# Spreading a linear-attention layer's values by DMA, and summing its states in TensorE column groups

## The diff under test

The values come out of their projection with channels on partitions. A DMA writes them to an HBM buffer, and two more read each row back to eight partitions; the transposes and ScalarE's spreading copies are gone. After each scan VectorE computes bonus * (key * value) + state in one pass, and GpSimd multiplies the result by r, so the separate bonus product is gone. The sums over key rows are eight matmuls that write four 32-partition groups of PSUM, followed by a copy and two transposes. The mixes read only their own 32 rows, alternately from row groups 0 and 2, into two banks. The schedule, the filler matmuls of the prologue (`FILL`, now with many more entries) and the order of some slots are also altered, and five weight loads are issued from ScalarE's queue in place of SyncE's.

```diff
+FILL = {('pro0', 'xT'): 11, ('pro0', 'mixin'): 10, ('pro0', 'mix0'): 8, ...
+            def replicate_v(c):
+                sp.wait_ge(v_s, c + 1)
+                sp.wait_ge(kv_s, 4 * c)
+                sp.dma_start(v_rows.rearrange("t h d n -> (h d) t n"), vT[:, :, :]).then_inc(v_out, 16)
+                sp.wait_ge(v_out, 16 * (c + 1))
+                for t in range(ET):
+                    src = v_rows[t].rearrange("h d n -> h (d n)")[:, None, :].to_broadcast([HT, SD, SD * T])
+                    sp.dma_start(vrep[:, t, :, :].rearrange("p d n -> p (d n)"), src).then_inc(vrep_in[t], 16)
...
             def receive(c, n):
-                pool.tensor_tensor(kv[:, n, :, :], states[:, t, d, 0:T], r, ALU.mult).then_inc(rs_s, 1)
+                pool.tensor_tensor(kv[:, n, :, :], kv[:, n, :, :], r, ALU.mult).then_inc(rs_s, 1)
...
             def value_gate(section, c):
-                act.wait_ge(v_s, c + 1)
-                for n in range(4):
-                    dst, src = spread_v(n)
-                    act.activation(dst, src, ACT.Copy).then_inc(vrep_s, 1)
+            def summed_states(section, c):
+                ps, free = l0_scratch(section, c, "red")
+                act.activation(yh[:, :, :], ps[:, 0:2 * T].rearrange("p (d n) -> p d n", d=2), ACT.Copy).then_inc(free, 1)
...
             def key_value(section, c, n):
-                dve.tensor_tensor(kv[:, n, :, :], ps[:, :].rearrange("p (d n) -> p d n", d=4), k,
-                                  ALU.mult).then_inc(free, 1)
+                dve.tensor_tensor(kv[:, n, :, :], vrep[:, t, dh * 4:dh * 4 + 4, :], k, ALU.mult).then_inc(kv_s, 1)
             def scans(c, n):
+                dve.wait_ge(scan_s, 4 * c + n + 1)
+                dve.scalar_tensor_tensor(kv[:, n, :, :], kv[:, n, :, :], col("bonus", t), states[:, t, d, 0:T],
+                                         ALU.mult, ALU.add).then_inc(bs_s, 1)
...
             def group_norm(section, c):
-                dve.tensor_tensor(heads(tmp), heads(v_sb[:, :]), spread(ps[:, E:E + H0]), ALU.mult).then_inc(gn_s, 1)
-                dve.tensor_tensor(att[:, :], ps[:, 0:E], tmp, ALU.add).then_inc(free, 1)
...
+                elif name == "mix0":
+                    read(section, b, "mixin")
+                    banks = [scratch(section, b, used) for used in ("mix0", "mix1")]
+                    for k in range(2):
+                        for t in range(ET):
+                            for n in range(2):
+                                g, r = MIX_ROWS[MIX_ORDER[MIX_USES[n][1][k]]]
+                                rows = slice(r * XM, (r + 1) * XM)
+                                last = pe.matmul(banks[n][:, (k * ET + t) * T:(k * ET + t + 1) * T],
+                                                 w2_sb[rows, g, t * P:(t + 1) * P], xxx[rows, g, :], start=True, stop=True)
...
-                    for d in range(4):
-                        last = pe.transpose(ps[:, d * T:(d + 1) * T], vrep[:, n, d, :], ident[:, :])
+                elif name == "red":
+                    for t in range(ET):
+                        pe.wait_ge(rs_s, 4 * c + 2 * t + 2)
+                        for g in range(4):
+                            last = pe.matmul(ps[g * 2 * HT:(g + 1) * 2 * HT, 0:2 * T],
+                                             head_ones[:, (1 - t) * HT:(3 - t) * HT],
+                                             kv[:, 2 * t:2 * t + 2, g, :], start=(t == 0), stop=(t == ET - 1))
-                            for d in range(dh * 4, dh * 4 + 4):
-                                last = pe.matmul(ps[:, t * P:(t + 1) * P], kv[:, n, d - dh * 4, :],
-                                                 select[:, :, SD - d:2 * SD - d], start=(d == 0), stop=(d == SD - 1))
+                elif name == "yh":
+                    for d in range(2):
+                        last = pe.transpose(ps[:, d * P:(d + 1) * P], yh[:, d, :], ident[:, :])
```

More of the change, by code:

```diff
@@ L39 @@
 SLOT_W, SLOT_K, SLOT_V, SLOT_R, SLOT_G = range(MIX)
+MIX_ROWS = {0: (0, 0), 1: (1, 0), 2: (0, 2), 3: (1, 2), 4: (1, 3)}
 MIX_USES = [("mix0", [0, 1]), ("mix1", [2, 3]), ("mix2", [4])]
@@ L73 @@
 HOLDS = {
-    "pro0": FRONT, "pro1": FRONT + BACK, "first": FRONT + BACK + L1_STAGES,
+    "pro0": FRONT, "pro1": FRONT + BACK + ["hi0", "lo0", "hi1", "lo1"], "first": FRONT + BACK + L1_STAGES,
     "loop": FRONT + BACK + L1_STAGES + LATE, "pre": BACK + L1_STAGES + LATE, "last": L1_STAGES + LATE, "tail": LATE,
 }
-FILL = {'xT': 9, 'mixin': 10, 'mix0': 5, 'dec1': 4, 'dec2': 3, 'vr0': 4, 'vr1': 2, 'vr2': 3, 'red': 4}
-SLOTS = {'pe': ['scores', 'a', 'project', 'turn', 'b', 'attend', 'c'], 'act': ['exp0', 'a', 'qk', 'exp1', 'b', 'turned', 'attended', 'c'], 'dve': ['max0', 'max1', 'a', 'qk', 'b', 'sums', 'turned', 'c'], 'pool': ['a', 'b', 'norm', 'c'], 'pe0': ['attend6', 'turn', 'project', 'start', 'attend7'], 'act0': ['turned', 'attend6', 'qk', 'start', 'attend7'], 'dve0': ['turned', 'qk', 'start']}
+FILL = {('pro0', 'xT'): 11, ('pro0', 'mixin'): 10, ('pro0', 'mix0'): 8, ('pro0', 'dec1'): 4, ('pro0', 'dec2'): 3, ('pro1', 'red'): 8, ('pro1', 'mixin'): 8, ('pro0', 'kv0'): 12, ('pro1', 'mix2'): 6, ('pro1', 'x2T'): 9, ('pro1', 'hrstd'): 5, ('pro1', 'kkrr'): 1, ('pro1', 'takex'): 16, ('pro0', 'vg'): 1, ('pro0', 'scan1'): 14, ('pro1', 'mix1'): 3, ('pro1', 'hi1'): 1, ('pro0', 'xhat'): 3, ('pro0', 'scan3'): 20, ('pro1', 'ffn'): 5, ('pro1', 'lo0'): 4, ('pro0', 'scan0'): 8, ('pro1', 'kv1'): 12, ('pro1', 'scan3'): 1, ('pro1', 'scan2'): 8, ('pro1', 'mix0'): 1, ('pro1', 'kv3'): 5, ('pro1', 'lo1'): 9, ('pro1', 'hi0'): 1, ('pro1', 'scan0'): 1, ('pro1', 'yh'): 1, ('pro0', 'kv1'): 5, ('pro1', 'ln1'): 2, ('pro0', 'takex'): 3}
@@ L81 @@
+SLOTS = {'pe': ['scores', 'a', 'project', 'turn', 'b', 'attend', 'c'], 'act': ['exp0', 'a', 'qk', 'exp1', 'b', 'turned', 'attended', 'c'], 'dve': ['max0', 'max1', 'a', 'qk', 'turned', 'b', 'sums', 'c'], 'pool': ['a', 'norm', 'b', 'c'], 'pe0': ['attend6', 'turn', 'project', 'start', 'attend7'], 'act0': ['turned', 'attend6', 'qk', 'start', 'attend7'], 'dve0': ['turned', 'start', 'qk']}
 SECTIONS = {
@@ L109, in rwkv_then_attention @@
                         wqkv, winj, wo1, out):
+    v_rows = nc.dram_tensor("v_rows", (ET, HT, SD, T), F32, kind="Internal").ap()
     plan = scratch_plan()
@@ L125, in rwkv_then_attention @@
         w1_sb = sb("w1_sb", [P, ET, MIX * XM])
[L126 to L129, removed]
+        w2_sb = sb("w2_sb", [P, 2, E])
+        dw1_sb = sb("dw1_sb", [P, ET, P])
+        dw2_sb = sb("dw2_sb", [P, E])
         wqk_sb = sb("wqk_sb", [P, 2, 2, 2 * HD])
@@ L135, in rwkv_then_attention @@
         ident = sb("ident", [P, P])
[L136 to L138 removed]
+        head_ones = sb("head_ones", [P, 3 * HT])
         minus_half = sb("minus_half", [P, H0])
@@ L155, in rwkv_then_attention @@
         xin = sb("xin", [P, ET, T])
-        bonus = sb("bonus", [P, ET, T])
         xhat2 = sb("xhat2", [P, E])
@@ L159, in rwkv_then_attention @@
         sx2 = sb("sx2", [P, ET, T])
-        xxx = sb("xxx", [P, T])
-        dtanh = xxx[0:XD, :]
-        xxx4 = sb("xxx4", [XM, T])
+        xxx = sb("xxx", [P, 2, T])
+        dtanh = sb("dtanh", [P, T])[:, :]
         x5 = sb("x5", [P, MIX, ET, T])
@@ L166, in rwkv_then_attention @@
         kr_sb = sb("kr_sb", [P, 2, ET, T])
-        v_sb = sb("v_sb", [P, E])
+        vT = sb("vT", [P, ET, T])
+        vrep = sb("vrep", [P, ET, SD, T])
         chain = sb("chain", [P, 4, 4, T + 1])
-        vrep = kv = chain[:, :, :, 1:T + 1]
+        kv = chain[:, :, :, 1:T + 1]
         g_sb = sb("g_sb", [P, ET, T])
@@ L174, in rwkv_then_attention @@
         states = sb("states", [P, ET, SD, T + 1])
-        bonus_v = sb("bonus_v", [P, E])
+        yh = sb("yh", [P, 2, T])
         att = sb("att", [P, E])
@@ L238, in rwkv_then_attention @@
         x5_s = sem("x5_s")
-        w_s, bonus_s, gate_s = sem("w_s"), sem("bonus_s"), sem("gate_s")
+        w_s, gate_s = sem("w_s"), sem("gate_s")
         s0_s = sem("s0_s")
         v_s = sem("v_s")
-        vrep_s = sem("vrep_s")
+        v_out = sem("v_out")
+        vrep_in = [sem(f"vrep_in{t}") for t in range(ET)]
+        kv_s = sem("kv_s")
+        bs_s = sem("bs_s")
+        yh_s = sem("yh_s")
         scan_s = sem("scan_s")
@@ L329, in _ @@
             sp.dma_start(w1_sb[:, :, :], maa_w1).then_inc(in_mix, 16)
[L330 to L336, removed]
+            for g in range(2):
+                sp.dma_start(w2_sb[:, g, :], maa_w2[g * XM:g * XM + P, :]).then_inc(in_mix, 16)
+            sp.dma_start(dw1_sb[:, :, 0:XD], decay_w1).then_inc(in_l0a, 16)
+            sp.dma_start(dw2_sb[0:XD, :], decay_w2).then_inc(in_l0a, 16)
             sp.dma_start(s0_all[:, :, :, :], state0).then_inc(in_state, 16)
@@ L341, in _ @@
             load_x(1)
[L342 to L346, removed]
             def load_u(b):
@@ L355, in store @@
                 sp.dma_start(out[b], o_sb[:, :]).then_inc(out_stored, 16)
+            replicate_v(0)
             load_u(1)
+            replicate_v(1)
```

(128 more changed lines are left out.)

50 lines of the change are left out of this document (16 added, 34 removed).

## The computation

```python
# layer 0, all float32
xn = ln(x); sx = shift(xn) - xn
xxx = tanh((xn + sx * maa_x) @ maa_w1).reshape(b, l, 5, 1, 32)
xxx = matmul(xxx, maa_w2).reshape(b, l, 5, E)              # five mixes, each over 32 rows
x5 = xn[:, :, None] + sx[:, :, None] * (maa_stack + xxx)
w = exp(-exp(time_decay + tanh(x5[1] @ decay_w1) @ decay_w2))
r, k, v, g = x5[3] @ Wr.T, x5[0] @ Wk.T, x5[2] @ Wv.T, silu(x5[4] @ Wg.T)
def step(s, rkvw):                                         # per token, per head: s is 8x8
    a = k_t[:, :, :, None] * v_t[:, :, None, :]
    out = einsum('bhk,bhkd->bhd', r_t, u * a + s)          # u: the bonus, one number per key channel
    return (a + w_t[:, :, :, None] * s, out)
att = group_norm(outs, groups of 8)
x = x + att * g @ Wo.T
x = x + sigmoid(xr @ Wr2.T) * (square(relu(xk @ Wk2.T)) @ Wv2.T)   # xk, xr from ln(x) and its shift
# layer 1: q, k, v = x and ctx through weights; softmax(q k / 8) v; Wo; + x; layer norm
```

## Baseline

| what | value |
|---|---|
| median of three runs | 595.93 us (594.73 to 598.01) |
| profiled execution: its time, its span | 596.38 us, 594.7 us |
| mean granted TensorE clock | 0.971 |
| busy over the span: TensorE / VectorE / ScalarE / GpSimd | 95% / 66% / 52% / 49% |
| granted clock by fortieths of the span, first ten (tenths of full speed) | 9 9 6 6 8 9 9 9 9 9 |
| DMA by fortieths, first four | 237, 420, 17, 1 GB/s |
| DMA from issue to landing | 128 KB (x): 2.2 us; 1,024 KB (l0w): 6.1 us; 2,048 KB (wqk): 11.1 and 16.7 us |

### Profiler output for the unedited kernel

How to read it: one execution, slowest core, us unless ns; L and a number is a source line. 1 busy time by engine, 2 the same in 40 slices (tenths; PEclk the granted TensorE clock), 3 DMA queues, 4 the chain that set the end, 5 groups by cost and what they waited for, 6 DMA issues and landing times.

```text
span 594.7 us, 12503 instructions
## 1 busy us (share of the span) xinstructions
PE 563.5 (95%) x4384; PEld 470.7 (79%) x4384; DVE 389.9 (66%) x900; ACT 311.1 (52%) x980; POOL 294.2 (49%) x319
## 2 busy tenths in 40 slices
PE   8768589999999999999999999999999999999995
PEld 7757488888888788888887788888888788878763
DVE  4464877767668667777668767777668746644552
ACT  1412335763567535862567535863567537655661
POOL 3362276265635665264635665274635653532351
PEclk9966899999999999999999999999999999999998
DMA  6900000000000000001000000000000000000000
GB/s 237 420 17 1 7 4 1 2 7 13 2 1 2 28 0 0 0 0 26 0 0 0 26 0 0 0 0 26 0 0 0 18 1 1 2 11 1 1 10 9
DMA packets 5900, 13.00 MB, mean 22 GB/s; under 512 B 784, under 2 KB 4464, under 8 KB 5104
## 3 DMA queue, kind: packets, MB, share of 16 engines
q1 hardware_dynamic: 5872, 12.62, 5.8%
HBM read 11.57 MB, written 1.05 MB: 21 GB/s over the span
## 4 chain that ended last, share of the span: by engine, by line
PE 75%; POOL 10%; issue 6%; DVE 6%; ACT 2%; POOLq 0%; DVEq 0%; ACTq 0%
PE qk_ps L1129 9%; PE s_ps L1155 8%; PE qk_ps L1130 8%; PE o_ps L1180 7%; PE t_ps L1168 7%; PE scr L1143 6%; POOL prob L470 6%; PE scr L1095 5%; PE scr L1189 5%; PE scr L1023 5%; PE scr L1055 4%; PE scr L1016 3%; PE scr L1083 2%; POOL chain L429 2%; PE o_ps L1263 2%
## 5 line engine op out<-in xcount | busy, mean ns | idle before, releaser
L470 POOL TENSOR_TENSOR prob<-prob,rden 128x512 f32<-128x512 f32 x128 | 136.4, 1087 | 129.5 <-DVE rden L871 129.5
L599 ACT ACTIVATE prob<-s_ps,nmax 128x256 f32<-128x256 f32 x256 | 119.4, 477 | 77.1 <-DVE nmax L863 77.1
L863 DVE TENSOR_REDUCE nmax<-s_ps 128x2 f32<-128x512 f32 x128 | 82.4, 686 | 43.9 <-PE s_ps L1155 43.9
L1129 PE MATMUL qk_ps<-z_sb,wqk_sb 128*128 128x128 f32 x512 | 103.9, 285 | 0.3 <-DVE z_sb L850 0.3
L1130 PE MATMUL qk_ps<-u_sb,wqk_sb 128*128 128x128 f32 x512 | 99.8, 277 | 0.0
L1129 PEld LDWEIGHTS qk_ps<-z_sb,wqk_sb 128*128 128x128 f32 x512 | 78.5, 193 | 5.5 <-issue 0.6
L1130 PEld LDWEIGHTS qk_ps<-u_sb,wqk_sb 128*128 128x128 f32 x512 | 78.6, 194 | 0.0
L429 POOL TENSOR_TENSOR chain<-states,kr_sb 128x512 f32<-128x512 f32 x32 | 41.5, 1302 | 69.8 <-DVE states L778 69.8
L856 DVE SCALAR_TENSOR_TENSOR q_lo<-qk_ps,cst,q_hi 128x256 fp32r<-128x256 f32 x64 | 30.8, 481 | 67.1 <-ACT k_hi L592 67.0
L1168 PE MATMUL t_ps<-ident,prob 128*128 128x128 f32 x512 | 68.6, 274 | 3.2 <-POOL prob L470 3.2
L1180 PE MATMUL o_ps<-probT,v_sb 128*64 128x256 f32 x512 | 69.4, 392 | 0.0
(11 more groups left out here) (141 smaller groups left out, 1082.2 us busy)
## 6 DMA issues: line engine op xcount, KB each, us to landing
l0w_sb<-in_l0w SPq DMA_DIRECT2D x2, 1024.0 KB, 6.1
wqk_sb<-in_wqkv SPq DMA_DIRECT2D x1, 2048.0 KB, 11.1
wqk_sb<-in_winj SPq DMA_DIRECT2D x1, 2048.0 KB, 16.7
x_sb<-in_x SPq DMA_DIRECT2D x8, 128.0 KB, 2.2
u_in<-in_ctx_in SPq DMA_DIRECT2D x8, 128.0 KB, 2.2
prob<-in_wqkv SPq DMA_DIRECT2D x1, 1024.0 KB, 19.0
probT<-in_winj SPq DMA_DIRECT2D x1, 1024.0 KB, 21.0
out_z<-o_sb SPq DMA_DIRECT2D x8, 128.0 KB, 1.7
```

The costliest lines, as they stand in the source:

```text
L470: pool.tensor_tensor(x, x, r, ALU.mult).then_inc(norm_s, 1)
L599: last = act.activation(prob[:, par, h, it, :], s_ps[h][:, it, :], ACT.Exp, bias=nmax[:, par, h, it:it + 1], accum_out=prob_sum[:, par, h, ...
L863: dve.tensor_reduce(nmax[:, p % 2, h, :], s_ps[h][:, :, :], AX.X, ALU.max, negate=True).then_inc(max_s, 1)
L1129: pe.matmul(dst, wqk_sb[:, 0, lt, o], z_sb[:, lt * P:(lt + 1) * P], start=True, stop=False)
```

## On the chip

New time over old: 1.0425, so slower.

The changed kernel took 621.49 us (median of four runs, 620.03 to 621.91) beside 595.41 us for the kernel before: a ratio of 1.0425, 95% interval 1.0389 to 1.0462. It is slower by 26 us; 557 us was forecast.

A forecast was written before the change was run, and what follows sets the result against it. TensorE was taken to bound the loop. From 595.9 us the forecast took 32 for six steps, 2.4 for the step without a front and 4 for the prologue, giving 557 us, range 545 to 570.

The forecast's parts named there:

- VectorE gains about 2 us of bonus passes and has room: Loop step: VectorE, busy 50.34 of 70 us, was to take about 2 us more without setting the time.
- TensorE time taken out of a step should come back nearly whole: Loop: TensorE, busy 69.77 of 70 us, sets the 67.1 us step; 5.4 us a step was to be saved.
- 1.1 was forecast: Loop step: eight sums in four column groups 1.1 us; first eight mixes in two row groups about 1.1, from 1.98.
- 32 us in six steps and 2.4 in the seventh: Loop: 5.4 us saved in each of six steps with front and back; 2.4 in the step without a front.
- 4 us gained by the forecast: Prologue: perhaps 10 us gained, against two exposed HBM round trips some 5 us each beyond the old copies; 4 counted.
- 2.2 out and about 6 back: Values' DMA round trip through HBM: 2.2 us out and about 6 back, by the landing times before.
- What was forecast as a gain: Prologue, 30 to 60 us at 0.63 clock: sums and mixes shrink more, fillers may raise the clock; perhaps 10 us.
- The other side: Late values stall TensorE 6 us in each of six steps, 10 in both prologue passes: about 613 us; slower 0.04.

## Afterwards

### Why the prediction was wrong

**The main cause.** Layer 1 goes by eight slots a step, each from the score matmuls of one pair of heads to those of the next. The pass that VectorE now makes after every scan (bonus times key-value product, plus state) made VectorE the limit of the slots with the scans, and took back what TensorE had saved. With that pass alone left out the kernel took 592.84 us in place of 621.49, 28.7 us less: a loop step took 63.3 us in place of 67.2 (mean of five), and layer 1 began at 95.7 us in place of 103.3. The 32 passes have 30.1 us of busy time (32 x 0.940), about what they cost. This is their price in the new order of the slots, which puts two scans with their passes into the sixth slot where each scan had a slot of its own; no run has the passes in the order of before, so how much of the price is the order's stays open. That the place matters is shown: with the second and third scan and their passes moved to the ends of their slots, and two scans so in the eighth, the kernel took 631.02 us and a loop step 69.0. The other causes lie in the prologue, where layer 1 began 23.1 us later: the moved weight loads and the values' trips through HBM.

**"VectorE gains about 2 us of bonus passes and has room": the step that failed.** The size was near. Four passes are 3.8 us a sequence; two bonus products (1.5 us) and two operations of the group norm (0.8 us) went for them, and VectorE's busy time over the span grew by 19.9 us (409.8 for 389.9), 2.5 a sequence. The room was not there. It was read from an average, 50.34 busy of 70 us. In the sixth slot of a step VectorE was already busy for 5.27 of 6.40 us before the change, with one scan. After it, with two scans and two passes, it was busy for 8.53 of 8.60, while TensorE, which had lost a value projection to the slot ahead, was busy for 5.27 and waited 1.74 us for the low part of the keys, which VectorE makes behind the second pass and the next scores need. Even without the passes VectorE is busy for 6.10 of 6.10 us there, so in this order part of the gain was not to be had in any case.

A pass also cost more than its 0.75 us. Beside a GpSimd product it took up to 1.49, and a scan 1.87 for 1.22. The Trainium skill ("SBUF — State Buffer", section "Who interferes with whom") says that a VectorE instruction with two SBUF inputs and a GpSimd instruction that reads SBUF hold the shared port in turn, and that the later one waits. The durations here agree: where the two overlap the pass took twice its lone time, the scan half as long again, and GpSimd's product 2.10 us for 1.19.

**"TensorE time taken out of a step should come back nearly whole": wrong through the above.** The sizes were right: the eight sums took 1.05 us back to back in the run with the bonus pass, the trips and the queue move all left out, where 1.1 was forecast, and eight mixes 1.09 where 1.1 was. The gain can be seen in the second to fourth and the eighth slot, which are shorter by 0.6 to 3.0 us (in the fourth a value projection moved away as well). It was 32 us in six steps and 2.4 in the seventh by the forecast; the seven steps together became 1.7 us longer. With the bonus pass, the trips and the queue move all left out they were 23.3 us shorter than before (430.7 for 453.9), a loop step 62.9 us, where the forecast amounts to 61.7. That the rest is VectorE's remaining limit in the sixth and seventh slot (5.8 and 5.9 us, where a step without layer 0 has 4.8 and 5.1) is read from the trace and was not tried by itself.

**The prologue: 4 us gained by the forecast, 23.1 lost.** Three terms.

- The weight loads' move to ScalarE's queue was not in the sum at all. The first layer's 1,024 KB, which landed 6.1 us after their issue, then took 20.2, and the first decay matmuls began 10.3 us later. With the loads back on SyncE's queue the kernel took 615.49 us, 6.0 less. The Trainium skill ("DMA: Bandwidth & Descriptors", section "Queues, rings and completion order") says that each DMA engine goes round between the queues that have work. The trace agrees: ahead of the five weight loads in one queue the same load took 6.2 us, beside them in another queue 20.2. The gain was smaller than the 9.1 us by which the decay matmuls came forward because the values' first copy then queued behind the weights, 6.84 us for 1.83.
- The trips were sized well: 6.6 and 7.1 us, where "2.2 out and about 6 back" was forecast, 5 us each beyond the old copies. Without them the kernel took 606.25 us, 15.2 less, 10.9 of it in the prologue.
- The bonus passes stand bare in the prologue, between scans that nothing hides, and were not in its sum either. Without them layer 1 began at 95.7 us and not at 103.3.

With all three left out layer 1 began at 81.2 us, beside 80.2 before, so they hold nearly all of the 23.1. With 131 of the 209 filler matmuls taken out as well it began at 77.3.

What was forecast as a gain did come: from the first sequence's group norm to the second's values the prologue fell from 24.6 us (36.08 to 60.65) to 18.0 (58.22 to 76.19), with smaller sums and mixes and a clock of 0.90 for 0.63 between 30 and 60 us. It was outweighed.

**The other side, as the prediction named it.** It put 613 us on a trip through HBM that misses its slot in every pass, with VectorE standing in order behind it. That its time is near the measured 621.49 is luck, for the mechanism is not the one that acted: in the loop step that was read VectorE waited 0.34 us for the values, and without any trip the step was still 66.5 us. VectorE did hold up the keys' low parts and so TensorE, but by its work and not by its waiting.

### What to carry to other kernels

Read room on the second engine in the stretch where its new work must stand, not from its share of a whole step: an engine that is idle for a quarter of the step may be full in the slots that matter. Work of much the same size in another place is not the same work: here four passes of 512 columns behind the scans replaced products and group-norm operations that stood in other slots. When the order of the slots changes too, count again what each slot holds on every engine. A load that is moved to another queue changes when all the other loads land; look at what waits for the smallest and earliest of them.

### What the runs showed of the hardware

- Behind the same wait TensorE's granted clock fell in some loop steps and not in others. In the sixth slot TensorE waited 1.74 us for the low part of the keys in four of the five loop steps and 1.31 in the other. In the next slot the clock was 1.00, 0.75, 0.69, 0.75 and 1.00; with 1.00 that slot took 5.8 us, with less 6.7 to 7.2. So part of the price of a wait can fall due after it, and what decides it is not shown here. Without the bonus pass, where TensorE waited 0.20 us at the same place, the clock there was 1.00 in all five. Three of these slots, the third without the bonus pass:

```profile
216.93:222.74 5.81, 5.21 (x46) 4.14 (x47) 5.78 (x11) 3.33 (x12) 3.53 (x4) 1.00 0.00 0
...
283.50:290.20 6.70, 6.70 (x48) 5.61 (x48) 6.29 (x12) 3.19 (x12) 3.92 (x4) 0.75 0.00 0
...
267.70:273.60 5.90, 5.52 (x46) 4.17 (x46) 5.90 (x10) 3.55 (x13) 4.73 (x6) 1.00 0.00 0
```

In the slot at 0.75 the scores took 1.32 us for 0.91, and the query and key matmuls first ran at 1.2 GHz in place of 2.4, 0.43 us each and then 0.22:

```profile
283.48 1.32 PE s_ps L1157 x12
...
285.95 0.43 PE qk_ps L1131 x2
...
287.55 0.22 PE qk_ps L1131 x2
```

- Sums in four 32-column groups of TensorE overlapped almost fully: eight matmuls of 256 columns took 1.05 us, where eight full-width ones take 3.46 (a quarter is 0.87). The line is from the chain of waits of the run with the bonus pass, the trips and the queue move left out:

```profile
38.92 1.05 PE scr L1070 x16
```

- A copy of 128 KB to HBM landed in 1.8 us at the median of eight, and in 6.84 behind weight loads of 6,656 KB issued ahead of it in the same queue.
